# Routing tokens to experts by an inverse table and gathers in place of scatters

### What does this kernel compute?

```python
h = tok(x)
h = h + attn0(layernorm(h))
top_w, top_idx = top_k(layernorm(h) @ W_gate, 2); top_w = softmax(top_w)
for e in range(8):
    out = out + combine[..., e, None] * (gelu(n @ W_in[e] + b_in[e]) @ W_out[e] + b_out[e])
h = h + out
h = h + mixer(layernorm(h))          # in_proj, out_proj
scores = softmax(layernorm(h) @ gate_w.T); topw, topi = top_k(scores, 2)
h = h + sum_e wdense[:, e] * ((silu(n @ wg[e]) * (n @ wu[e])) @ wd[e]) + shared(n)
```

### What does the change do?

The scatters and `slot_rows` are gone. While a route runs, each normalized pair is stored to `normed_rows` in DRAM in token order. After the slots are known, VectorE builds for every token copy two one-hot rows (the slot's row among 128, and the slot's group of 128 among 74, this one times the token's number), and 44 matmuls add their products up to a table `holders`: the token of each slot. In the expert stages GpSimd gathers each job's 256 rows by this table, two indirect transfers a job. The shared expert reads its rows from `normed_rows`. The mixer's weights are split during the tokenizer, `split_and_scatter` is gone, and x0's first expert is loaded and split during r0; r0 also stores `hidden` to `stream` at its start.

```diff
@@ tokenize @@
+            load_patches(0)
+            with sp.Fori(0, SPLITS) as c:
+                load_patches(c + 1)
+                sp.wait_ge(low_done, c + 1)
+                sp.dma_start(raw[:, :, :], io["in_proj"].rearrange("(k p) (c n) -> c p k n", p=128, n=COLS)[c]).then_inc(raw_loaded, 16)
+            load_patches(PAIRS - 1)
...
+            with act.Fori(0, SPLITS) as i:
+                act.dma_start(to_clear[0:whole].rearrange("(c p s) e -> c p (s e)", p=128, c=SPLITS)[i], zeros[:, :]).then_inc(cleared, 16)
+                act.wait_ge(raw_loaded, 16 * i + 16)
+                act.copy(w_hi[:, :, bass.ds(i * COLS, COLS)], raw[:, :, :]).then_inc(high_done, 1)
                 turn(i)
...
+            def split_low(c):
+                v.wait_ge(high_done, c + 1)
+                part = bass.ds(c * COLS, COLS)
+                v.tensor_tensor(w_lo[:, :, part], raw[:, :, :], w_hi[:, :, part].bitcast(F32), ALU.subtract).then_inc(low_done, 1)
@@ route @@
+            def keep(i):
+                sp.wait_ge(normed_ready, 2 * i + 2)
+                sp.dma_start(normed_rows.rearrange("(i t r) e -> i r t e", t=2, r=R)[i], normed_half[:, :, :]).then_inc(kept, 16)
...
-            with pool.Fori(0, PAIRS) as i:
-                for half in range(2):
-                    pool.wait_ge(normed_ready, 2 * i + half + 1)
-                    pool.tensor_copy(normed_all[:, 2 * i + half, :], normed_half[:, half, :]).then_inc(kept, 1)
+            for part in range(SPLITS):
+                pool.wait_ge(split_high, part + 1)
+                split.split_low(pool, 0, part, SPLITS)
...
+            for c in range(2):
+                pe.wait_ge(hot_ready, c + 1)
+                for t in range(NT):
+                    ins = pe.matmul(ps_holders[:, 0:HALVES], row_hot[:, c, t, :], half_token[:, c, t, :],
+                                    start=(c == 0 and t == 0), stop=(c == 1 and t == NT - 1))
...
             def front_normed(i):
...
-                v.wait_ge(kept, 2 * i + 2)
+                v.wait_ge(kept, 16 * i + 16)
...
+            step(v.tensor_scalar(half_i[:, :, :], slots[:, :, :].bitcast(I32), 7, None, ALU.logical_shift_right))
+            step(v.tensor_copy(half_f[:, :, :], half_i[:, :, :]))
+            step(v.scalar_tensor_tensor(row_f[:, :, :], half_f[:, :, :], -128.0, slot_f[:, :, :], ALU.mult, ALU.add))
+            for c in range(2):
+                v.tensor_tensor(half_token[:, c], count_up[:, 0:HALVES].unsqueeze(1).broadcast_to([R, NT, HALVES]),
+                                tile_rows(half_f[:, c, :], HALVES), ALU.is_equal).then_inc(hot_step, 1)
+                v.tensor_tensor(row_hot[:, c], count_up[:, :].unsqueeze(1).broadcast_to([R, NT, 128]),
+                                tile_rows(row_f[:, c, :], 128), ALU.is_equal).then_inc(hot_step, 1)
+                v.wait_ge(hot_step, 2 * c + 2)
+                v.tensor_tensor(half_token[:, c], half_token[:, c].bitcast(F32), tile_rows(token[:, :], HALVES), ALU.mult).then_inc(hot_ready, 1)
+            v.wait_ge(holders_ready, 1)
+            v.tensor_copy(holders[:, :], ps_holders[:, 0:HALVES])
@@ run_experts @@
-            def load_rows_of(job):
-                sp.dma_start(rows[:, :, :], slot_rows.rearrange("(j s p) e -> j p s e", s=SUB, p=128)[job]).then_inc(rows_loaded, 16)
+            def gather(job):
+                pool.tensor_copy(index[:, :], holders[:, bass.ds(SUB * job, SUB)]).then_inc(index_ready, 1)
+                pool.wait_ge(index_ready, job + 1)
+                pool.tensor_tensor(mark[:, 1:2], mark[:, 0:1], mark[:, 0:1], ALU.add).then_inc(marked, 1)
+                for s in range(SUB):
+                    pool.indirect_dma_start(rows[:, s, :], None, normed_rows,
+                                            bass.IndirectOffsetOnAxis(ap=index[:, s:s + 1], axis=0)).then_inc(rows_loaded, 16)
@@ share_experts @@
-                v.tensor_copy(normed[:, :, :], normed_all[:, bass.ds(2 * (i + start), 2), :]).then_inc(normed_ready, 1)
+                sp.dma_start(normed[:, :, :], normed_rows.rearrange("(i t r) e -> i r t e", t=2, r=R)[i + start]).then_inc(normed_ready, 16)
-                scatter_rows(pool, scattered, slots, normed_all, slot_rows)
```

More of the change, by code:

```diff
@@ L188, in _, with load_patches @@
         def _(sp):
-            with sp.Fori(0, PAIRS) as i:
+            def load_patches(i):
                 for half in range(2):
@@ L234, in turn @@
                 turned_high(i + 1)
[L237 to L243, removed]
+            whole = SPLITS * 128 * (zeros.shape[1] // E)
+            rest = to_clear[whole:].rearrange("(p s) e -> p (s e)", p=128)
+            act.dma_start(rest, zeros[:, 0:rest.shape[1]]).then_inc(cleared, 16)
+            with act.Fori(0, SPLITS) as i:
+                act.dma_start(to_clear[0:whole].rearrange("(c p s) e -> c p (s e)", p=128, c=SPLITS)[i], zeros[:, :]).then_inc(cleared, 16)
+                act.wait_ge(raw_loaded, 16 * i + 16)
+                act.copy(w_hi[:, :, bass.ds(i * COLS, COLS)], raw[:, :, :]).then_inc(high_done, 1)
                 turn(i)
             turn(PAIRS - 2)
+            act.wait_ge(out_loaded, 32)
+            for m in range(Z_TILES):
+                act.activation(w_out[:, m, :], raw_out[:, m, :], ACT.Copy, scale=norm[:, m:m + 1])
             std_of(PAIRS - 1, mv2, std2, 1)
-            act.wait_ge(cleared, 16 * (pieces + 1) * len(to_clear))
+            act.wait_ge(cleared, 16 * (SPLITS + 1))
         @block.gpsimd
@@ L323, in _ @@
             per_turn = 2 * 2 + 2
-            with v.Fori(0, PAIRS - 1) as i:
+            with v.Fori(0, SPLITS) as i:
                 step.enter(i, per_turn)
-                turn(i, False)
-                step.leave(PAIRS - 1, per_turn)
+                turn(i, False, True)
+                step.leave(SPLITS, per_turn)
+            turn(PAIRS - 2, False)
             turn(PAIRS - 1, True)
@@ L557, with route @@
 SLOTS = (MAX_JOBS + 2) * JOB
+HALVES = SLOTS // 128
 MOST = -(-TOK // JOB)
 BIG = 1e38
-def route(nc, space, name, gate_dram, scores_softmaxed, hidden, normed_all, slots, shares, jobs, stream,
-          ident, eps, spare, shared=None, shared_dram=None, expert=None, expert_dram=None):
+def route(nc, space, name, gate_dram, scores_softmaxed, hidden, normed_rows, slots, holders, shares, jobs, stream,
+          ident, eps, spare, split, split_dram, expert=None, expert_dram=None):
     with ExitStack() as stack:
@@ L596, in route @@
         place = sb("place", [R, NT, EXPERTS])
+        both, expd = rest, place
         over = sb("over", [R, EXPERTS, MOST - 1])
@@ L633, in _, with load @@
             sp.dma_start(gate[:, :, :], gate_dram.rearrange("(k p) n -> p k n", p=128)).then_inc(loaded, 16)
[L634 to L639 removed]
+            def load(i):
+                sp.wait_ge(hidden_in, 16 * i + 16)
+                sp.dma_start(hidden[:, bass.ds(2 * i, 2), :], stream.rearrange("(i t) r e -> i r t e", t=2)[i]).then_inc(hidden_in, 16)
+            def keep(i):
+                sp.wait_ge(normed_ready, 2 * i + 2)
+                sp.dma_start(normed_rows.rearrange("(i t r) e -> i r t e", t=2, r=R)[i], normed_half[:, :, :]).then_inc(kept, 16)
+            if load_hidden:
+                sp.sem_inc(hidden_in, 16)
+                load(0)
+                load(1)
+            with sp.Fori(0, PAIRS - 2) as i:
+                keep(i)
+                if load_hidden:
+                    load(i + 2)
+            keep(PAIRS - 2)
+            keep(PAIRS - 1)
+            sp.wait_ge(kept, 16 * (PAIRS + 1))
         @block.gpsimd
@@ L702, in turn @@
                     act.copy(normedT[:, half, :, :].rearrange("p k r -> p (k r)"), ps_turned[half][:, 0:G2]).then_inc(normedT_ready, 1)
-            SPLITS = 6 if shared else 0
-            first_turns = 4 if shared else PAIRS
+            first_turns = 4
+            if not load_hidden:
+                n = split.load(act, split_loaded, *split_dram, 0)
+                act.dma_start(stream.rearrange("t r e -> r t e"), hidden[:, :, :]).then_inc(hidden_out, 16)
+            act.wait_ge(counted_up, 1)
+            act.copy(count_up[:, :], ps_const[0:R, 0:128]).then_inc(count_kept, 1)
+            act.wait_ge(counted_up, 2)
+            act.copy(token[:, :], ps_const[0:R, 128:128 + NT]).then_inc(tokens_ready, 1)
             with act.Fori(0, first_turns) as i:
                 turn(i)
[L708 to L711, removed]
+            if load_hidden:
+                n = split.load(act, split_loaded, *split_dram, 0)
+            with act.Fori(first_turns, PAIRS - SPLITS) as i:
+                turn(i)
+            if expert:
                 m = expert.load(act, expert_loaded, *expert_dram, 0)
@@ L714, in _ @@
                 turn(PAIRS - SPLITS + part)
[L715 to L719, removed]
+                act.wait_ge(split_loaded, 16 * n)
+                split.split_high(act, 0, part, SPLITS).then_inc(split_high, 1)
+            if expert:
                 act.wait_ge(expert_loaded, 16 * m)
```

(130 more changed lines are left out.)

173 lines of the change are left out of this document (71 added, 102 removed).

### What did one profiled run look like?

The page is one execution under the profiler, slowest core; times in us unless marked ns, Lnnn a source line. Parts: engine busy times, 40 slices in busy tenths (PEclk is TensorE's granted clock), DMA queues, the critical chain, the costliest instruction groups (busy, mean ns, idle before and its releaser), DMA issues. The chain is left out here.

```text
span 2100.2 us, 37042 instructions
## 1 busy us (share of the span) xinstructions
PE 1673.4 (80%) x11554; PEld 1455.0 (69%) x11554; DVE 1344.0 (64%) x3623; ACT 780.8 (37%) x1994; POOL 439.3 (21%) x514
## 2 busy tenths in 40 slices
PE   5879600799996588989889889898898449899887
PEld 3658500799996567867667677676686349788887
DVE  4755522665654677777688677776775376566667
ACT  1224203454542526436356264363551222233211
POOL 1220163121110302202012022020200147222055
PEclk8889555999998789989889789798897559999989
DMA  5620055332221201201112112011110312333222
GB/s 189 270 85 0 0 173 158 113 126 88 83 86 50 48 25 37 49 22 40 37 34 45 30 31 54 17 41 35 33 34 22 107 30 78 119 106 112 71 68 79
DMA packets 136261, 148.27 MB, mean 71 GB/s; under 512 B 61528, under 2 KB 115996, under 8 KB 133800
## 3 DMA queue, kind: packets, MB, share of 16 engines
q1 hardware_dynamic: 102210, 72.71, 12.3%
q0 software_dynamic: 27360, 50.55, 8.2%
q10 hardware_dynamic: 6576, 23.78, 2.9%
HBM read 79.65 MB, written 55.02 MB: 64 GB/s over the span
## 5 line engine op out<-in xcount | busy, mean ns | idle before, releaser
L1696 DVE SCALAR_TENSOR_TENSOR mx_xs<-mx_padded,mx_taps,mx_xs 128x228 f32<-128x228 f32 x594 | 232.7, 454 | 10.2 <-ACT mx_xs L1552 7.8
L1157 PE MATMUL x_ps_up<-x_rowsT_hi,x_up_hi 128*128 128x256 f32 (+1 forms) x668 | 196.7, 294 | 37.4 <-DVE x_rowsT_lo L1076 14.4
L1872 PE MATMUL mx_ps_fm<-mx_att_block,mx_vals 114*64 114x114 f32 x1408 | 165.7, 390 | 53.7 <-DMA mx_att_block<-mx_att 53.6
L1157 PE MATMUL x_ps_up<-x_rowsT_lo,x_up_hi 128*128 128x256 f32 (+1 forms) x668 | 192.3, 288 | 0.0
L1157 PE MATMUL x_ps_up<-x_rowsT_hi,x_up_lo 128*128 128x256 f32 (+1 forms) x668 | 191.8, 287 | 0.0
L1881 PE MATMUL mx_ps_out<-w_out,mx_zs 128*114 128x256 f32 x704 | 175.6, 393 | 3.8 <-DVE mx_zs L1770 3.8
L1872 PEld LDWEIGHTS mx_ps_fm<-mx_att_block,mx_vals 114*64 114x64 f32 x1408 | 115.1, 159 | 88.9 <-DMA mx_att_block<-mx_att 46.3
L1571 ACT ACTIVATE mx_y<-mx_zs 128x456 f32<-128x456 f32 x88 | 51.4, 584 | 324.8 <-DVE mx_zs L1770 324.8
L1157 PEld LDWEIGHTS x_ps_up<-x_rowsT_hi,x_up_hi 128*128 128x128 f32 (+1 forms) x668 | 128.3, 192 | 46.0 <-issue 29.6
L1881 PEld LDWEIGHTS mx_ps_out<-w_out,mx_zs 128*114 128x114 f32 x704 | 119.0, 179 | 56.5 <-issue 27.9
L1492 POOL TENSOR_TENSOR mx_mark<-mx_mark 1x1 f32<-1x1 f32 x11 | 4.9, 441 | 732.6 <-DVE mx_index L1592 639.4
(11 more groups left out here) (319 smaller groups left out, 4866.8 us busy)
## 6 DMA issues: line engine op xcount, KB each, us to landing
x_rows<-slot_rows SPq DMA_DIRECT2D x52, 256.0 KB, 2.7
expert_rows<-x_result SPq DMA_DIRECT2D x48, 256.0 KB, 2.2
mx_att_block<-mx_att SPq DMA_DIRECT2D x264, 45.1 KB
slot_rows<-tk_zeros ACTq DMA_DIRECT2D x9, 1024.0 KB, 5.6
expert_rows<-tk_zeros ACTq DMA_DIRECT2D x9, 1024.0 KB, 7.6
x_up_raw<-in_w_in POOLq DMA_DIRECT2D x8, 1024.0 KB
x_down_raw<-in_w_out POOLq DMA_DIRECT2D x8, 1024.0 KB
tk_patches<-in_patches SPq DMA_DIRECT2D x22, 342.0 KB
```

The source lines that it names most:

```text
L1157: ins = pe.matmul(out, wt[p][:, u, k, m * 128:m * 128 + w], xt[:, k, :], start=(k == 0 and c == 0), stop=(k == KE - 1 and c == 2))
L1696: v.scalar_tensor_tensor(dst, padded[:, n % RING, :, c:c + SEQ], taps[:, n, c:c + 1], dst, ALU.mult, ALU.add).then_inc(conv_step if c < TA ...
L1872: ins = pe.matmul(ps_fm[g % 2][low * HD:(low + 1) * HD, m * G2 + h * R:m * G2 + (h + 1) * R], vals[:, g % 2, h, n, :], att_block[:, g % 2, ...
```

### How fast was the old version?

| what | us |
|---|---|
| median of 3 runs | 2097.07 (2096.5 to 2100.26) |
| the profiled execution's own time | 2101.91 |
| span of its profile | 2100.2 |
| TensorE matmul busy | 1673.4 (80%) |
| VectorE busy | 1344.0 (64%) |
| ScalarE busy | 780.8 (37%) |
| GpSimd busy | 439.3 (21%) |

### What happened to the run time?

New time over old: 1.013, so slower.

The change made the kernel slower: 2125.15 us median of 4 runs (2118.08 to 2133.13) against 2096.78 us (2094.95 to 2100.26), a ratio of 1.013 with a 95% interval of 1.0085 to 1.0175. Run again later it took 2119.9 us against 2094.1, 1.0119 (1.0068 to 1.0169). Times of one kernel spread by some 10 to 30 us (the kernel before: 2080.8 to 2111.4 over 19 runs), so stages are compared by their length in the profiles and kernels by medians.

What follows compares the result with a forecast made beforehand. It took the kernel as bound by successive stages, mostly TensorE, except the scatter stretch after the first route. 2097 - 90 (gain) + 72 (sum of costs) = 2079 us, range 2045 to 2108.

Steps and rivals of the forecast that it cites:

- Taking the scatters and the first expert's load out of the way: After the first route, up to the experts' work: 38 us where 128 stood, a gain of 90 us.
- the second scatter beside the shared expert: Beside the shared expert, where TensorE is busy 20.00 of 20 us: removing this scatter gains next to nothing.
- the tokenizer's splits fill idle time on VectorE and ScalarE: 4 us: In the tokenizer: splitting the mixer's weights there fills idle time on two engines and costs 4 us.
- The way to the other side: Route turns each wait 2 us for stores (44 us), gathers delay 48 jobs (10 us): about 2111 us; no separate chance.
- The one-hot products and the table: In each route: products about 13.5 us, second half of the matmuls some 5.5, rest 1; 20 us, 40 in all.
- The stores of normalized rows: In the route loops: stores just about fit, but 4.6 MB of early transfers cost 10 us first route, 7 second.
- Gathers cost little: In the expert stages: late gathers within jobs cost 5 us; first gathers and loads, shared expert included, 6.
- 11 were forecast: Second experts and shared expert together: 6 us for first gathers and loads, 5 for late gathers within jobs.

### Why was the prediction wrong?

The forecast was 2079 us (2045 to 2108); it came to 2125, slower where faster was forecast. By the stages of the two profiles the change was to bring 18 us and cost 15.8, a miss of 34 us: 26.5 of it lie in the tokenizer and 9.8 in the mixer, and the other stages together nearly cancel.

**The gain came as forecast.** Taking the scatters and the first expert's load out of the way was to give 90 us; the stretch from the end of the first route to the mixer's first matmul shrank by 97.0 us. That the second scatter beside the shared expert hid behind TensorE was right too: without it that part took 80.0 us, 75.7 before.

**The step that failed, and the main cause: "the tokenizer's splits fill idle time on VectorE and ScalarE: 4 us".** They cost 30.5. The work does fit idle time; the wait for it does not. The mixer's raw weights pass through one buffer, and the copy out of it stands on ScalarE ahead of the standard deviation on which the tokenizer's own loop hangs. So subtract, load (9.8 us), copy (1.05 us), deviation, normalization and the next subtract form one ring of 13.86 us, where a turn took about 10.2 before. With a second buffer and the loads a turn ahead the tokenizer fell from 175 to 150.2 us with the same load time and the same work; with the loops written out in the same way but one buffer it stayed at 174.1. What was left of the splits, 5.7 us over the kernel before, is near the 4 that were forecast. I had costed engine time and not followed who waits for the buffer. The way to the other side that the forecast named (every route turn waiting 2 us for its store, gathers holding up jobs, 2111 us) was not it either: the loops of the two routes grew by 23 us where it had 44, and the second experts did not get longer.

**A term that was missing: the code of VectorE.** The mixer's own code is the same in both kernels, yet it took 956.4 and 960.6 us in two profiles of the change, 946.6 before. At each of the nine jumps back to the start of its loop VectorE stands still for about 2.1 us at the first instruction and, new with the change, for about 2.6 us more two source lines further down, waiting for nothing that the profile shows. With VectorE's tokenizer loop written out, which leaves the mixer's code as it was and only moves it, both were gone, the mixer took 941.9 us and the kernel 2101.15 us instead of 2120 to 2125. So 19 to 24 us of this kernel's time hang on VectorE's code ahead of the mixer, 14.5 to 18.7 of them seen in the mixer's profiles; the kernel before pays the first stand-still too, 5 to 7 us of its mixer. The profile's instruction queue shows what goes with it: about five packets of 8 KB in each turn of the loop in the change and in the kernel before, none with the loop written out. Whose code they carry the profile does not say; that writing out VectorE's loop alone ended them points to VectorE's. The Trainium skill, "Runtime: NRT & Kernel Launch", section "Instruction fetch mechanics", says that a taken branch to code that is not held forces a fetch before execution goes on. The trace agrees on the place, 2.07 us at the first instruction of the loop, with a packet of that queue starting in it. The page gives this as one reason why loops are better unrolled; here the mixer's loop kept its branch and lost both stand-stills, so the branch alone is not the cause, and which code was held no run shows.

**The routes cost what was forecast in sum, not in parts.** The one-hot products and the table were sized at 20 us in each route; in the first they took 18.6 from the first product to the table. The stores of normalized rows were to cost 10 us in the first route and 7 in the second; the loops grew by 17.1 and 6.2. In the first route the mechanism was right, loads and stores in the way of early turns, and the size was off: the 2.6 MB store of `hidden` held up three turns to 8.0 to 8.8 us. Moved behind the turns (with the second buffer in the tokenizer), it left ten turns of 43.3 us where 54.4 stood; but with ScalarE waiting for it ahead of its exponential, the tail grew by 12.2 us and the gain was gone, and with the wait behind it the kernel took 2064.3 us.

**Gathers cost little, as forecast.** The second experts took 199.5 us, 200.4 before, though GpSimd now issues every job's rows. What was lost behind the second route lies in the shared expert, which now loads its rows from DRAM: its two parts grew by 4.3 and 6.4 us (at the start of the second TensorE now waits 16.05 us until rows have landed, 6.78 before). With the second experts that is 9.8 us where 11 were forecast.

With the second buffer and written-out loops the change took 2082.0 us, 0.9941 (0.9907 to 0.9976) of before: near the forecast of 2079, once the two costs that it missed were out. That it comes so near is partly luck: its mixer, at 939.4 us, is also 7 us shorter than that of the kernel before, which has the first stand-still, and no term of the forecast counted this.

### What carries over to other kernels?

Work that "fills idle time" brings its waits with it: follow a single buffer round (load, use, release, next load) and ask whether a use of it stands in an engine's queue ahead of something that the loop around it needs; if so, and if the ring is longer than the old turn, it is the new turn. Put a wait for a transfer that nobody needs yet behind the last instruction that others need. When a stage that was not touched gets longer, look for idle time with the releaser "issue" at the head of its loop, and count the packets of the instruction queues in that loop, not over the whole run.

### What did the runs show of the hardware that was not expected?

VectorE stood still for 2.1 us, or 2.1 and 2.6 us, at each of nine jumps back to the start of a loop, and whether it did was changed by writing out another loop of its code far ahead. The mixer took 939.4 to 942.0 us without these stand-stills, in five kernels, 946.6 with the first and 956.4 and 960.6 with both. Between 800 and 1500 us the instruction queue moved 42 packets with one stand-still in a turn, 40 with two and none without.

A chunk of 0.5 MB landed 9.8 us after its issue (8.8 to 10.7 in the run with two buffers) behind 0.7 MB of patches in the same queue and beside 1 MB of clearing writes, while windows of 20 us in the change show the DMA engines busy for 0.38 to 0.61 of the time between 60 and 120 us.
